# Attention beside a complex layer: three real products in place of four

## The diff under test

The four products of the complex layer, xr Wr, xi (-Wi), xr Wi and xi Wr, become three: k1 = (xr+xi) Wr, k2 = xr (Wi-Wr) and k3 = xi (Wr+Wi). The real half is k1 - k3, the imaginary half k1 + k2. GpSimd makes the two weight sums in place of the negated copy, once, and the sum xr+xi of each tile into `XS`, 128x512 bf16. In each tile TensorE makes k2 and k1 after the scores, in the two halves of `pf`, and k3 between the two halves of the values (for the first tile within the scores of the second), in the half of `pf` that k2 leaves. VectorE adds k2 and k1 to `xr` after the tile's maximum and subtracts k3 during the next tile's scores. `ident` and the buffers of the statistics share the memory of `XS`. The declarations of the new semaphores (`s_k1`, `s_k2`, `s_k3`, `s_add1`, `s_add2`, `s_add3`, `s_xs`, `s_wsum`) are left out here.

```diff
     xr = E(nc.sbuf_tensor("xr", [128, 2, D], F32))
     cb = E(nc.sbuf_tensor("cb", [128, D], F32))
     ub = E(nc.sbuf_tensor("ub", [128, D], F32))
+
+    XS = E(nc.sbuf_tensor("XS", [128, 4, 128], BF16))
     junk = E(nc.sbuf_tensor("junk", [128, D], BF16))
-    ident = E(nc.sbuf_tensor("ident", [128, 128], BF16))
     bc = E(nc.sbuf_tensor("bc", [128, 3, 8], BF16))
     cc = E(nc.sbuf_tensor("cc", [128, 9], F32))
     su = E(nc.sbuf_tensor("su", [128, 1], F32))
     nsc = E(nc.sbuf_tensor("nsc", [128, 1], F32))
-    bn6 = E(nc.sbuf_tensor("bn6", [128, 4, 12], F32))
-    bn2 = E(nc.sbuf_tensor("bn2", [128, 4, 2], F32))
-    vep = E(nc.sbuf_tensor("vep", [128, 4, 1], F32))
-    sd1 = E(nc.sbuf_tensor("sd1", [128, 4, 1], F32))
     rstd = E(nc.sbuf_tensor("rstd", [128, NT], F32))
     nmr = E(nc.sbuf_tensor("nmr", [128, NT], F32))
     c2 = E(nc.sbuf_tensor("c2", [128, NT], F32))
...
     W2T = V[:, 16:24, :]
     W1raw = A
     W34 = ET[:, :, :, :].rearrange("p a b c -> p (a b c)").rearrange("p (k n) -> p k n", k=8)
+    ident = XS[:, 0, :]
+    bn6 = XS[:, 1, 0:96].bitcast(F32).rearrange("p (s n) -> p s n", s=4)
+    bn2 = XS[:, 1, 96:112].bitcast(F32).rearrange("p (s n) -> p s n", s=4)
+    vep = XS[:, 1, 112:120].bitcast(F32).unsqueeze(2)
+    sd1 = XS[:, 1, 120:128].bitcast(F32).unsqueeze(2)
     xnn = [Et[:, 0:1024], Et[:, 1024:2048]]
     wring = [Et[:, 2048:3072].rearrange("p (j n) -> p j n", j=8),
              Et[:, 3072:4096].rearrange("p (j n) -> p j n", j=8)]
...
         for k in range(2, NT):
             ln_apply(k)
         e.wait_ge(d_wf, 128)
-        e.tensor_scalar_mul(Wf[:, :, 1024:1536], Wf[:, :, 512:1024], -1.0).then_inc(s_nwi, 1)
+        e.tensor_tensor(Wf[:, :, 1024:1536], Wf[:, :, 0:512], Wf[:, :, 512:1024],
+                        ALU.add).then_inc(s_wsum, 1)
+        e.wait_ge(s_wsum, 1)
+        e.tensor_tensor(Wf[:, :, 512:1024], Wf[:, :, 512:1024], Wf[:, :, 0:512],
+                        ALU.subtract).then_inc(s_wsum, 1)
         e.wait_ge(s_cbe, 2)
         for i in range(NT):
+            if i == 0:
+                e.wait_ge(s_pt[0], sq_xn(NT - 2) // 2 + 1)
+                e.wait_ge(s_pt[1], sq_xn(NT - 1) // 2 + 1)
+            else:
+                e.wait_ge(s_k1, i)
+            e.tensor_tensor(XS[:, :, :], XT[:, 0:4, rows(i)], XT[:, 4:8, rows(i)],
+                            ALU.add).then_inc(s_xs, 1)
             e.wait_ge(s_rraw, i + 1)
             e.tensor_tensor(xr[:, i % 2, :], xr[:, i % 2, :], cb[:, :],
                             ALU.add).then_inc(s_cba, 1)
...
         e.tensor_scalar(c2[:, :], nmr[:, :], su[:, 0:1], cc[:, 8:9],
                         ALU.mult, ALU.add).then_inc(s_c2, 1)

-        def add_ffn(o):
-            e.wait_ge(s_fmm, o + 1)
-            e.wait_ge(s_cba, o + 1)
-            e.tensor_add(xr[:, o % 2, :], xr[:, o % 2, :], pf[:, :]).then_inc(s_addf, 1)
+
+
+        def add_k12(i):
+            s = i % 2
+            e.wait_ge(s_cba, i + 1)
+            e.wait_ge(s_k2, i + 1)
+            e.tensor_add(xr[:, s, 512:1024], xr[:, s, 512:1024], pf[:, 512:1024]
+                         ).then_inc(s_add2, 1)
+            e.wait_ge(s_k1, i + 1)
+            e.wait_ge(s_add2, i + 1)
+            both = xr[:, s, :].rearrange("p (h n) -> p h n", h=2)
+            e.tensor_add(both, both, pf[:, 0:512].unsqueeze(1).broadcast_to([128, 2, 512])
+                         ).then_inc(s_add1, 1)
+
+        def sub_k3(i):
+            s = i % 2
+            e.wait_ge(s_k3, i + 1)
+            e.wait_ge(s_add1, i + 1)
+            e.tensor_sub(xr[:, s, 0:512], xr[:, s, 0:512], pf[:, 512:1024]
+                         ).then_inc(s_add3, 1)

         def combine(o):
             e.wait_ge(s_exp, 2 * o + 2)
...
             e.wait_ge(s_rs, o + 1)
             e.reciprocal(rrv[:, :], rsm[:, :]).then_inc(s_rr, 1)
             e.wait_ge(s_rr, o + 1)
-            e.wait_ge(s_addf, o + 1)
+            e.wait_ge(s_add3, o + 1)

         e.wait_ge(s_nsc, 1)
         e.wait_ge(s_c2, 1)
...
             for tb in range(NTB):
                 e.wait_ge(s_smm, NTB * i + tb + 1)
                 e.reduce_max(mx8[:, tb:tb + 1], bank[tb % 4], axis=AX.X).then_inc(s_smx, 1)
-                if tb == 2 and i >= 1:
-                    add_ffn(i - 1)
+                if tb == (6 if i == 1 else 2) and i >= 1:
+                    sub_k3(i - 1)
                 if tb == 6:
                     e.wait_ge(d_xr[i % 2], 16 * (i // 2 + 1))
                     e.scalar_tensor_tensor(junk[:, :], xr[:, i % 2, :], 1.0, ub[:, :],
...
                 e.wait_ge(s_exp, 2 * i)
             e.scalar_tensor_tensor(ngm[:, :], mxr[:, :], rrow[:, 0:1], nsc[:, :],
                                    ALU.subtract, ALU.mult).then_inc(s_ngm, 1)
+            add_k12(i)
             if i >= 1:
                 o = i - 1
                 combine(o)
...
                 e.scalar_tensor_tensor(xr[:, o % 2, :], po[:, :], rrv[:, 0:1],
                                        xr[:, o % 2, :], ALU.mult, ALU.add).then_inc(s_cmb, 1)
         o = NT - 1
-        add_ffn(o)
+        sub_k3(o)
         combine(o)
         for h in range(2):
             hs = slice(h * 512, (h + 1) * 512)
...
                 g_group(0)
             v_tile(k)

-        def scores(i):
-            if i % 4 == 0:
-                e.wait_ge(s_gev, 8 * (i // 4) + 8)
-            for tb in range(NTB):
+        def scores(i, blocks):
+            for tb in blocks:
+                if tb == 0 and i % 4 == 0:
+                    e.wait_ge(s_gev, 8 * (i // 4) + 8)
                 if tb >= 4:
                     e.wait_ge(s_scp, 4 * i + tb - 3)
                 elif tb == 0 and i % 4 != 0:
...
                                   start=(c == 0), stop=(c == 7))
                 mm.then_inc(s_smm, 1)

-        def ffn(i):
+
+        def ffn12(i):
             if i == 0:
-                e.wait_ge(s_nwi, 1)
+                e.wait_ge(s_wsum, 2)
                 e.wait_ge(s_vev, NT - 1)
             else:
-                e.wait_ge(s_addf, i)
-            for o in range(2):
-                for c in range(8):
-                    if c < 4:
-                        w = Wf[:, c, 512 * o:512 * (o + 1)]
-                    elif o == 0:
-                        w = Wf[:, c - 4, 1024:1536]
-                    else:
-                        w = Wf[:, c - 4, 0:512]
-                    mm = e.matmul(pf[:, o * 512:(o + 1) * 512], XT[:, c, rows(i)], w,
-                                  start=(c == 0), stop=(c == 7))
-            mm.then_inc(s_fmm, 1)
+                e.wait_ge(s_add3, i)
+            for c in range(4):
+                mm = e.matmul(pf[:, 512:1024], XT[:, c, rows(i)], Wf[:, c, 512:1024],
+                              start=(c == 0), stop=(c == 3))
+            mm.then_inc(s_k2, 1)
+            e.wait_ge(s_xs, i + 1)
+            if i >= 1:
+                e.wait_ge(s_add1, i)
+            for c in range(4):
+                mm = e.matmul(pf[:, 0:512], XS[:, c, :], Wf[:, c, 0:512],
+                              start=(c == 0), stop=(c == 3))
+            mm.then_inc(s_k1, 1)
+
+        def ffn3(i):
+            e.wait_ge(s_add2, i + 1)
+            for c in range(4):
+                mm = e.matmul(pf[:, 512:1024], XT[:, 4 + c, rows(i)], Wf[:, c, 1024:1536],
+                              start=(c == 0), stop=(c == 3))
+            mm.then_inc(s_k3, 1)

         def values(i, h):

...
                 mm.then_inc(s_pv, 1)

         for i in range(NT):
-            scores(i)
-            ffn(i)
+            scores(i, range(4))
+            if i == 1:
+                ffn3(0)
+            scores(i, range(4, NTB))
+            ffn12(i)
             if i >= 1:
                 values(i - 1, 1)
+                ffn3(i)
             if i % 4 == 3 and i + 1 < NT:
                 g_group(i // 4 + 1)
             if i >= 1:
```

More of the change, by code:

```diff
@@ L121, in build_nc @@
     s_cm, s_am, s_ubm = sem("cm"), sem("am"), sem("ubm")
-    s_gmm, s_smm, s_fmm, s_pv, s_pvl = sem("gmm"), sem("smm"), sem("fmm"), sem("pv"), sem("pvl")
+    s_gmm, s_smm, s_pv, s_pvl = sem("gmm"), sem("smm"), sem("pv"), sem("pvl")
+    s_k1, s_k2, s_k3 = sem("k1"), sem("k2"), sem("k3")
     s_pt = [sem("pt0"), sem("pt1")]
@@ L129, in build_nc @@
     s_smx, s_mxc, s_rraw, s_rrow = sem("smx"), sem("mxc"), sem("rraw"), sem("rrow")
-    s_mxr, s_ngm, s_addf, s_rs = sem("mxr"), sem("ngm"), sem("addf"), sem("rs")
+    s_mxr, s_ngm, s_rs = sem("mxr"), sem("ngm"), sem("rs")
+    s_add1, s_add2, s_add3 = sem("add1"), sem("add2"), sem("add3")
     s_rr, s_cmb = sem("rr"), sem("cmb")
@@ L134, in build_nc @@
     s_vev, s_ae, s_gev, s_scp, s_exp = sem("vev"), sem("ae"), sem("gev"), sem("scp"), sem("exp")
-    s_id, s_nsc, s_lnap, s_nwi, s_cba = sem("id"), sem("nsc"), sem("lnap"), sem("nwi"), sem("cba")
+    s_id, s_nsc, s_lnap, s_wsum, s_cba = sem("id"), sem("nsc"), sem("lnap"), sem("wsum"), sem("cba")
+    s_xs = sem("xs")
     d_g, d_bb, d_bc = sem("d_g"), sem("d_bb"), sem("d_bc")
```

## What the kernel has to compute

```python
xn = _layernorm(x)                       # x: (8, 4096, 1024), one (4096, 1024) per core
# attention
Q = xn @ W1 + b1; K = xn @ W2 + b2; V = xn @ W3 + b3
attn = softmax(einsum('bse,bte->bst', Q, K) / sqrt(1024))
a = einsum('bst,bte->bse', attn, V) @ W4 + b4
# complex layer: G1, G2 unfold to (512, 512)
x_real, x_imag = split(xn, 2, axis=-1)
out_real = x_real @ W_real.T - x_imag @ W_imag.T + bias_real
out_imag = x_real @ W_imag.T + x_imag @ W_real.T + bias_imag
return x + a + concatenate([out_real, out_imag], axis=-1)
```

## Where the time went without the edit

| what | value |
|---|---|
| time, median of 3 runs | 1365.54 us (1359.58, 1365.54, 1367.47) |
| the profiled execution's own time | 1359.69 us |
| its span, slowest core | 1357.9 us (cores 1349.5 to 1357.9 us) |
| mean granted TensorE clock, each core | 0.999 to 1.000 |
| busy: TensorE (PE), VectorE (DVE), ScalarE (ACT), GpSimd (POOL) | 98%, 32%, 25%, 9% |
| scores, L650 (2,048 matmuls) | 447.2 us busy |
| values, L684 (1,984 matmuls) | 434.4 us busy |
| complex layer, L669 (512 matmuls) | 115.7 us busy |

### Profiler output for the unedited kernel

How to read it: one execution, slowest core, us unless ns; L and a number is a source line. 1 busy time by engine, 2 the same in 40 slices (tenths; PEclk the granted TensorE clock), 3 DMA queues, 4 the chain that set the end, 5 groups by cost and what they waited for, 6 DMA issues and landing times.

```text
span 1357.9 us, 16855 instructions; the slowest of 8 cores (1349.5 to 1357.9 us)
## 1 busy us (share of the span) xinstructions
PE 1325.9 (98%) x6520; PEld 618.2 (46%) x6520; DVE 437.7 (32%) x782; ACT 340.7 (25%) x469; POOL 127.5 (9%) x82
## 2 busy tenths in 40 slices
PE   4999999999999999999999999999999999999998
PEld 2455555444444444444444444444444444444443
DVE  2152355133333333333333323331333133313331
ACT  1343444331221122212222121222122211222111
POOL 3020124010000000000000001000010001000010
PEclk9999999999999999999999999999999999999999
DMA  9961374032213220332023302231322222222222
GB/s 163 181 155 35 60 162 118 1 63 62 62 39 80 69 63 32 73 80 66 32 63 76 79 32 63 63 79 46 63 63 65 60 62 63 63 62 62 63 62 62
DMA packets 190182, 96.56 MB, mean 71 GB/s; under 512 B 171152, under 2 KB 173208, under 8 KB 190104
## 3 DMA queue, kind: packets, MB, share of 16 engines
q1 hardware_dynamic: 182776, 87.09, 26.8%
q0 software_dynamic: 7328, 8.40, 4.5%
HBM read 52.48 MB, written 17.83 MB: 52 GB/s over the span
## 4 chain that ended last, share of the span: by engine, by line
PE 96%; DMA 2%; DVE 1%; issue 1%; ACT 0%; POOL 0%; DVEq 0%; POOLq 0%; ACTq 0%
PE ring L650 32%; PE po L684 32%; PE ring L548 8%; PE pf L669 8%; PE po L531 4%; PE pf L531 4%; DMA V<-W 2%; PE ring L501 2%; PE po L574 1%; PE pf L627 1%; PE po L705 1%; PE po L627 1%; PE pf L574 1%; ACT V L460 0%; PE ring L617 0%
## 5 line engine op out<-in xcount | busy, mean ns | idle before, releaser
L650 PE MATMUL ring<-XT,GT 128*128 128x512 bf16 x2048 | 447.2, 379 | 1.9 <-ACT Et L486 1.9
L684 PE MATMUL po<-V,ET 128*128 128x512 bf16 x1984 | 434.4, 379 | 0.0
L650 PEld LDWEIGHTS ring<-XT,GT 128*128 128x128 bf16 x2048 | 200.4, 98 | 243.7 <-issue 2.4
L684 PEld LDWEIGHTS po<-V,ET 128*128 128x128 bf16 x1984 | 194.2, 98 | 234.1
L366 DVE TENSOR_REDUCE mx<-ring 128x1 f32<-128x512 f32 x256 | 176.5, 689 | 208.8 <-PE ring L650 208.8
L391 DVE SCALAR_TENSOR_TENSOR xr<-po,rrv,xr 128x1024 f32<-128x1024 f32 x31 | 39.8, 1284 | 528.3 <-PE po L684 528.3
L481 ACT ACTIVATE S<-ring 128x512 f32<-128x512 f32 x128 | 76.4, 597 | 462.1 <-DVE mx L366 462.1
L261 POOL TENSOR_TENSOR xr<-xr,cb 128x1024 f32<-128x1024 f32 x32 | 74.9, 2340 | 1013.0 <-DVE junk L371 1013.0
L486 ACT ACTIVATE Et<-ring,ngm 128x2048 bf16<-128x2048 f32 x32 | 62.9, 1967 | 277.1 <-DVE ngm L385 277.1
L669 PE MATMUL pf<-Wf,XT 128*128 128x512 bf16 x512 | 115.7, 379 | 0.0
L548 PE MATMUL ring<-XT,A 128*128 128x512 bf16 x512 | 111.8, 379 | 0.0
(11 more groups left out here) (86 smaller groups left out, 504.1 us busy)
## 6 DMA issues: line engine op xcount, KB each, us to landing
xr<-x SPq DMA_DIRECT2D x42, 512.0 KB, 3.6
out<-xr SPq DMA_DIRECT2D x31, 512.0 KB, 2.6
S<-x SPq DMA_DIRECT2D x22, 512.0 KB, 4.6
V<-W POOLq DMA_DIRECT2D x2, 2048.0 KB, 34.0
V<-W POOLq DMA_DIRECT2D x4, 512.0 KB, 37.4
A<-W POOLq DMA_DIRECT2D x1, 2048.0 KB, 51.1
scr<-GT SPq DMA_DIRECT2D x2, 512.0 KB, 28.0
Wf<-scr SPq DMA_DIRECT2D x8, 128.0 KB, 6.9
```

What stands on the lines that cost most here:

```text
L650: mm = e.matmul(bank[tb % 4], GT[:, c, rows(i % 4)], XT[:, c, tb * 512:(tb + 1) * 512], start=(c == 0), stop=(c == 7))
L684: mm = e.matmul(po[:, v * 512:(v + 1) * 512], ET[:, i % 2, tj, :], V[:, tj, v * 512:(v + 1) * 512], start=(tj == 16), stop=(tj == 15))
```

## Timing with the edit

Run time went down by 1.7%.

The changed kernel takes 1338.79 us (median of 4 runs, 1338.22 to 1341.49) against 1363.64 us (median of 4, 1359.58 to 1367.47). The ratio on record is 0.9832 with a 95% interval of 0.9807 to 0.9856, faster by 1.7%; the two medians alone give 0.9818. In some executions the cores of one die run at a lower granted clock (0.83 to 0.96) and the kernel takes 4 to 18% longer, as one of the two runs with GpSimd's sum held back did (1571.94 us), and every ratio here leaves such executions out. The profiled execution took 1338.22 us, its slowest core (core 4) 1336.7 us; the cores lie between 1326.4 and 1336.7 us.

What follows compares the result with a forecast made beforehand. The kernel was taken to be bound by TensorE (96% of the last chain). The gain was 31 x 0.86 - 0.86 - 1.2 - 0.3 = 24.3 us, giving 1341 us, range 1333 to 1348.

Steps and rivals of the forecast that it cites:

- a few microseconds taken off for the first tile: At the first tile: 0.86 us for the third product, 1.2 us for the maximum, 0.3 us for two waits.
- GpSimd's sum of the two input halves: On GpSimd in each tile: adding 512 bf16 elements takes about 1.2 us, with a whole tile of time for it.
- VectorE's sum that frees the half of `pf` for the third product: In each tile: the second sum ends near 819, the third product is issued at about 822.4, over 3 us to spare.
- The strongest way to slower: In each tile: second sum over 4 us later than reckoned, TensorE waits 1.2 us, about 1376 us; chance of slower 0.03.
- the small addition of maximum and row term: On VectorE: this 1.08 us operation seems held by GpSimd; its end moves from 816.67 to 817.9 if GpSimd's new addition follows.
- nothing won there: At the first tile: the second tile's scores already wait 1.91 us for the exponential, so a shorter layer only lengthens this.
- the held maximum: At the first tile: the maximum, held on VectorE by GpSimd's addition, may cost 1.2 us.
- the late subtraction of the third product: Two waits for the late subtraction add perhaps 0.3 us.

## Afterwards

### Why the prediction was right

The forecast was 1341 us, from 1333 to 1348; measured were 1338.79 us. It went by the matmuls left out: 4 of the 16 of the complex layer in each of 32 row tiles, at 0.216 us each, in a loop bound by TensorE, with a few microseconds taken off for the first tile.

**The main cause is the left-out matmuls.** The loop is bound by TensorE, which stood still nowhere in the steady tiles before and stands still nowhere in them now. A 512-column matmul costs it 0.216 us, and leaving out 4 of 144 per tile takes the tile from 31.08 to 30.22 us. From the first value product to the end the kernel is 25.08 us shorter (1062.09 to 1037.01); 30 tiles of four matmuls less, 25.9 us, minus the second tile's third product, which now lies behind this boundary, 0.86 us, are 25.0 us. With the whole change in place but one product made twice, so that there are 16 again, the tile took 31.08 us and the kernel 1364.51 us, 1.0038 of the kernel before (1.0021 to 1.0055). With four matmuls simply left out of the kernel before (the imaginary half then lacks one product) and nothing added, it took 1336.78 us, 0.9826 of the kernel before, with the same steady tiles. So the gain is the left-out matmuls alone, and neither the new order nor the sums move the steady part.

**What was added stays in the shade.** The forecast had GpSimd's sum of the two input halves at 1.2 us; it took 1.15 us. VectorE's sum that frees the half of `pf` for the third product was to end over 3 us before TensorE needs it; it ends 4.0 us before. The strongest way to slower, a wait of TensorE for that sum in each tile, did not come. Its price was given a little low: 1.2 us in each of the 31 tiles with such a wait, on 1341 us, are 1378 us and not 1376 us.

**Which operation GpSimd holds was named wrongly.** The forecast took it that a small VectorE operation lasts until GpSimd's operation beside it ends. It moved the end of the small addition of maximum and row term to that of GpSimd's second operation. That addition still ended with GpSimd's bias addition (809.35 and 809.33 us in a steady tile); the next VectorE operation, the negated maximum, was held instead, 0.92 us where it takes 0.22 us. The delay of the exponential is 0.7 us, not 1.2 us. With GpSimd's sum held back until the negated maximum is out, that operation takes 0.22 us again. The Trainium skill, GPSIMD Engine Reference, in its specifications, says that GpSimd shares its SBUF interfaces with VectorE and that the two collide where a VectorE instruction has two SBUF inputs; both small operations read two inputs in SBUF, and the sum that reads PSUM beside SBUF was not held (0.69 us beside GpSimd, 0.68 us without), so the traces agree.

**The first tile was right in direction and too cheap.** The forecast had nothing won there: the second tile's scores wait for the exponential anyway, and the third product moves into them. It took off 0.86 us for this product, 1.2 us for the held maximum and 0.3 us for the late subtraction of the third product. The wait went from 1.91 to 4.39 us (reckoned were 1.91 + 1.73 + 1.2 = 4.84), and the 0.3 us for the late subtraction did not show. But the stretch from the first scores to the first value product became 2.47 us longer (36.60 to 39.07 us). The terms of the forecast, 0.86 + 1.2 + 0.3 less the 1.73 us by which the second tile's layer is shorter before this boundary, make 0.63 us. The missing term is the clock: behind the idle time TensorE's granted clock was 0.51 for 5.4 us, its lower level of 1.2 GHz, and four blocks of scores (32 matmuls) took 9.49 instead of 6.91 us, 2.58 us more. With this, and with the maximum held 0.45 us less than reckoned and nothing for the subtraction, 0.63 - 0.45 - 0.3 + 2.58 = 2.46 us. With the wait filled by 16 matmuls of no use, it shrank to 0.94 us, the clock stayed at 1.00, and the stretch took 36.49 us instead of 39.07.

**The sum.** 24.3 us were forecast; the medians are 24.9 us apart, but the traces show 25.08 - 2.47 = 22.6 us from the first scores on. The forecast's own sum with the measured terms, 31 x 0.863 less 0.86 for the moved product, 0.76 for the exponential's delay at this tile (4.08 us from the layer's start instead of 3.32) and 2.58 for the clock, is 22.6 us too. So the nearness of 24.3 to 24.9 us is partly luck: the start of the kernel differs by microseconds from core to core and run to run (first scores at 259.21 us in one profiled core, 260.62 in the other), and the forecast lacked the 2.58 us of the clock. The level was also taken from 1365.54 us, the median of three runs that lay 8 us apart; the 8 comparable later runs of the kernel before have a median of 1359.66 us. A start that was rather high and a gain that was rather large offset each other in the 1341 us.

### What to carry to other kernels

Where TensorE's rows show no idle time before them, count matmuls times the distance from one to the next (0.216 us here, not the row's 379 ns), and spend the slack of the other engines freely as long as each handover keeps its reserve. Take out of the sum the places where TensorE already waits: work left out there only makes the wait longer. And look at the granted clock right behind a wait that grows: its price (2.58 us here) can exceed the wait's own growth (2.48 us), and a few useful or even useless matmuls in the wait can be cheaper than the idle time.

### What the runs showed of the hardware

- The clock behind one idle stretch within otherwise dense matmuls, by the length of that stretch (the granted clock between 268 and 305 us on 8 cores of each of six profiled executions): after 0.94 us and after 1.91 us it stayed at 1.00 on all 8; after 2.8 us it fell on 3, after 3.61 us on 5, and after 3.62 and 4.39 us on all 8. Within one execution the cores run the same program and wait equally long, so the length alone does not decide; what else does was not tried. On the cores of the changed kernel the loss lay between 1.3 us (core 6, the four blocks in 8.19 us) and 2.9 us (core 2, in 9.83 us). The Trainium skill, TensorE: Matmul & The Clock Gate, in Part 1 on the clock gate, names two levels, 1.2 and 2.4 GHz, with activity releasing the throttle. The rows agree: on core 4 of the changed kernel, between 280.70 and 286.10 us the clock was 0.51 and then 1.00.
- The 128x1 VectorE operation of the negated maximum took 0.92 us instead of 0.22 us while GpSimd was in the middle of a 1.15 us addition, and 0.22 us again once that addition came later. The 128x1 operation before it took 1.09 us and ended with GpSimd's addition of 2.34 us; it was never seen without one beside it. Such a delay costs time only where the operation stands between TensorE and the exponential that it waits for; here that was one tile in 32.
